# A recommendation tower on one core: six ring banks used in pairs, a new order of stages, one-hots built from SBUF, and the first ids spread by TensorE

**Trace summary.** How to read it: one execution, slowest core, us unless ns; L and a number is a source line. 1 busy time by engine, 2 the same in 40 slices (tenths; PEclk the granted TensorE clock), 3 DMA queues, 4 the chain that set the end, 5 groups by cost and what they waited for, 6 DMA issues and landing times.

```text
span 512.3 us, 14192 instructions
## 1 busy us (share of the span) xinstructions
PE 407.0 (79%) x6280; PEld 362.0 (71%) x6280; DVE 262.3 (51%) x323; ACT 208.9 (41%) x436; POOL 253.4 (49%) x265
## 2 busy tenths in 40 slices
PE   6697727767887799776979699786988678889977
PEld 5586616766876688765868598675978578787755
DVE  3589604655464645654455646555364654653220
ACT  3466302335342444344343554445243543437432
POOL 5767875552555545552555535553555525540000
PEclk9979956887899879897898969997898978999989
DMA  7993251231222232221323222221222212210000
GB/s 171 231 238 97 68 161 42 76 107 35 71 61 69 64 59 70 62 70 37 63 69 74 64 43 74 64 73 47 64 67 69 64 37 70 62 39 1 4 1 0
DMA packets 27972, 36.34 MB, mean 71 GB/s; under 512 B 9151, under 2 KB 21959, under 8 KB 27912
## 3 DMA queue, kind: packets, MB, share of 16 engines
q1 hardware_dynamic: 19704, 18.65, 14.5%
q0 software_dynamic: 8192, 16.79, 13.3%
q10 hardware_dynamic: 16, 0.01, 0.0%
HBM read 35.42 MB, written 0.01 MB: 69 GB/s over the span
## 4 chain that ended last, share of the span: by engine, by line
PE 74%; issue 13%; ACT 5%; DVE 4%; another core or an unknown queue 3%; DMA 1%; SPq 0%; ACTq 0%; DVEq 0%
PE ring L411 16%; PE ring L412 15%; PE gram L449 10%; PE ring L485 8%; PE ring L431 7%; PE ring L494 6%; PE ring L409 4%; PE ring L483 3%; DVE pairs_and_more L674 2%; PE ring L472 2%; ACT xt L567 2%; PE ring L461 2%; PE ring L503 1%; DVE onehot L651 1%
## 5 line engine op out<-in xcount | busy, mean ns | idle before, releaser
L359 POOL DMA_INDIRECT rows<-in_tbl,ids_all x256 | 247.9, 968 | 201.8 <-PE gram L449 125.7
L651 DVE TENSOR_TENSOR onehot<-idb,vrow 125x1024 fp32r<-125x1024 f32 x160 | 192.3, 1222 | 131.1 <-PE ring L412 49.2
L411 PE MATMUL ring<-onehot,table_hi 125*128 125x256 f32 x608 | 177.3, 323 | 25.9 <-issue 11.4
L412 PE MATMUL ring<-onehot,table_lo 125*128 125x256 f32 x608 | 165.0, 303 | 0.0
L411 PEld LDWEIGHTS ring<-onehot,table_hi 125*128 125x128 f32 x608 | 129.0, 212 | 33.0 <-issue 14.1
L412 PEld LDWEIGHTS ring<-onehot,table_lo 125*128 125x128 f32 x608 | 129.5, 213 | 0.9
L559 ACT COPY xt<-ring 128x256 f32<-128x256 f32 x80 | 54.3, 679 | 133.1 <-PE ring L412 59.0
L449 PE MATMUL gram<-xt 128*27 128x26 f32 x4096 | 56.6, 202 | 40.4 <-issue 39.6
L449 PEld LDWEIGHTS gram<-xt 128*27 128x27 f32 x4096 | 48.3, 115 | 50.9 <-issue 47.1
L567 ACT COPY xt<-ring 128x512 f32<-128x512 f32 (+1 forms) x56 | 51.4, 986 | 28.2 <-remote 19.6
L431 PE MATMUL ring<-ident,rows 128*128 128x128 f32 x256 | 38.7, 286 | 12.1 <-issue 8.5
(11 more groups left out here) (41 smaller groups left out, 212.6 us busy)
## 6 DMA issues: line engine op xcount, KB each, us to landing
ids_spread<-in_ids_t SPq DMA_DIRECT2D x70, 128.0 KB
rows<-in_tbl,ids_all POOLq DMA_INDIRECT x256
xt<-in_tbl SPq DMA_DIRECT2D x6, 448.0 KB
w<-in_tbl SPq DMA_DIRECT2D x3, 448.0 KB
rows<-in_ids_t SPq DMA_DIRECT2D x10, 128.0 KB, 5.0
dense<-in_r_dense_features SPq DMA_DIRECT2D x16, 64.0 KB
w<-in_W_top SPq DMA_DIRECT2D x4, 256.0 KB
w<-in_W_top SPq DMA_DIRECT2D x1, 512.0 KB
```

Of the source, the lines that this page charges most:

```text
L359: pool.indirect_dma_start(rows[:, i % ROWS, :], None, aps[f"tbl_{f}"], bass.IndirectOffsetOnAxis(ap=ids_all[:, k, f:f + 1].bitcast(U32), a ...
L411: pe.matmul(ps, table_hi[:, m, c * KC + k, :], chosen, start=first, stop=False)
L412: last = pe.matmul(ps, table_lo[:, m, c * KC + k, :], chosen, start=False, stop=final)
L651: dve.tensor_tensor(onehot[:, (CH * u + c) % SLOTS], idb[0:VP, u % 2, 0:BS].unsqueeze(1).to_broadcast([VP, KC, BS]), vrow[:, c * KC:(c + 1 ...
```

**Old kernel.**

| what | value |
|---|---|
| measured time | 520.44 us median of 3 runs (517.43 to 521.42) |
| the profiled execution's own time | 514.09 us, span 512.3 us |
| TensorE busy | 407.0 us, 79% of the span |
| VectorE, GpSimd, ScalarE busy | 262.3, 253.4, 208.9 us |
| granted TensorE clock, mean of the span | 0.893 |
| TensorE busy in 0:55, 55:110, 220:275 us | 41.62, 33.66, 43.83 of 55 us |
| one-hot on VectorE (L651) | 160 of 1222 ns |
| eviction of a lookup (L559) | 80 of 679 ns |
| chain that ended last | PE 74%, issue 13%, ACT 5%, DVE 4% |

**Reference program.**

```python
e = stack([tbl_f[ids[:, f]] for f in range(26)], axis=1)          # 2048 x 26 x 128, f32
c = concatenate([dense[:, None, :], e], axis=1)                   # 2048 x 27 x 128
inter = einsum('bfd,bgd->bfg', c, c)[:, triu_i, triu_j]           # 351 pairs of each sample
h = concatenate([dense, inter, dense], axis=1)                    # 2048 x 607
h = maximum(h @ W_top1 + b_top1, 0)                               # 512 wide
h = maximum(h @ W_top2 + b_top2, 0)                               # 256 wide
y = h @ W_top3                                                    # 2048 x 1
```

**Modification.** The two PSUM banks of converted ids go to the ring, which has six banks. Converted ids lie in SBUF instead, and each chunk of a one-hot matrix is built by four operations with a scalar for each partition in place of one with two broadcast operands. Lookups share a bank two by two (six units for ten tables), and so do the blocks of layer 1, of layer 2 and of the pairs. The order of the stages between the product steps is new. The ids of the first batch come in one transfer of 10 rows, are converted, and TensorE spreads them over the partitions through the ring; ten broadcast transfers of 128 KB are gone. The buffer of gathered rows has 41 places in place of 45.

```diff
-ROWS = 45
+ROWS = 41
-    RING = 4
+    RING = 6
+    UNITS = [(0, 1), (2, 3), (4,), (5, 6), (7,), (8, 9)]
...
         for n in range(NB):
+            first, last = n == 0, n == NB - 1
             yield "products", n, 0, 0
             yield from lookups(n + 1, 0)
             yield from layer("layer1", n - 1, 0)
-            yield from lookups(n + 1, 1)
-            yield from layer("layer1", n - 1, 1)
-            yield from lookups(n + 1, 2)
+            if first:
+                yield from lookups(n + 1, 1)
+            else:
+                yield from rows(n, 1, 0, 1)
 
             yield "products", n, 1, 0
-            if n == 0:
+            if first:
+                yield from lookups(n + 1, 2)
+                yield from rows(n, 1, 0, 1, 2, 3, 4)
+            else:
+                yield from rows(n, 1, 2, 3, 4)
+                yield from layer("layer1", n - 1, 1)
+                yield from lookups(n + 1, 1, 2)
+
+            yield "products", n, 2, 0
+            if not last:
+                yield from layer("layer2", n - 1, 0)
                 yield from lookups(n + 1, 3)
-            yield from rows(n, 1, 0, 1)
-            yield from layer("layer1", n - 1, 2)
-            if n > 0:
-                yield from lookups(n + 1, 3)
-            yield from rows(n, 1, 2, 3)
-            yield from layer("layer1", n - 1, 3)
-            yield from rows(n, 1, 4)
+                yield from layer("layer3", n - 1, 0)
+                yield from rows(n + 1, 0, 0, 1)
+
+            yield "products", n, 3, 0
+            if last:
+                yield from layer("layer2", n - 1, 0)
             yield from lookups(n + 1, 4)
-            if n == NB - 1:
-                yield from layer("layer2", n - 1, 0)
-
-            yield "products", n, 2, 0
+            yield from layer("unblock", n, 0, 1)
             yield from lookups(n + 1, 5)
-            if n < NB - 1:
-                yield from layer("layer2", n - 1, 0)
-            yield from lookups(n + 1, 6)
-            yield from layer("layer2", n - 1, 1)
-            yield from lookups(n + 1, 7)
-            if n < NB - 1:
-                yield from layer("layer3", n - 1, 0)
-
-            yield "products", n, 3, 0
-            if n == NB - 1:
-                yield from layer("layer3", n - 1, 0)
-            yield from lookups(n + 1, 8)
-            yield from layer("unblock", n, 0, 1)
-            yield from rows(n + 1, 0, 0, 1)
             yield from layer("unblock", n, 2, 3)
             yield from rows(n + 1, 0, 2, 3, 4)
-            yield from lookups(n + 1, 9)
-            yield from layer("pairs", n, 0, 1, 2)
-        yield from layer("layer1", NB - 1, 0, 1, 2, 3)
-        yield from layer("layer2", NB - 1, 0, 1)
+            if last:
+                yield from layer("layer3", n - 1, 0)
+            yield from layer("pairs", n, 0, 1)
+        yield from layer("layer1", NB - 1, 0, 1)
+        yield from layer("layer2", NB - 1, 0)
...
-        idb = ctx.enter_context(nc.psum_tensor("idb", [P, 2, 512], F32))
+        ids_float = sb("ids_float", [P, 2, BS])
...
+            sp.dma_start(first_ids_i, aps["ids_t"][:, 0:BS]).then_inc(first_ids_landed, 16)
             sp.dma_start(ids_all[:], ids.rearrange("(t p) f -> p t f", p=P)).then_inc(ids_landed, 16)
             for m in range(NL):
-                spread_ids(m)
                 load_raw(m)
...
+            def spread_first_ids(m):
...
+                ps = claim("first_ids", 0, m, 0)
+                pe.matmul(ps[0:VP, 0:BS], ident[0:NL, m:m + 1].to_broadcast([NL, VP]), first_ids, start=True,
+                          stop=True).then_inc(ring_filled, 1)
...
+                f0, f = 1 + NG + UNITS[unit][0], len(UNITS[unit])
+                act.copy(XT[:, n % 2, :, f0:f0 + f].rearrange("d s f -> d f s"),
+                         ps[:, 0:f * BS].rearrange("d (f s) -> d f s", f=f)).then_inc(left("lookup", n, unit, 0), 1)
...
-                act.activation(h_next[:, b, :], ps[:, 0:BS], ACT.Relu, bias=bias[:, b:b + 1]).then_inc(left(stage, n, b, 0), 1)
+                for i in range(2):
+                    block = 2 * b + i
+                    last = act.activation(h_next[:, block, :], ps[:, i * BS:(i + 1) * BS], ACT.Relu,
+                                          bias=bias[:, block:block + 1])
+                last.then_inc(left(stage, n, b, 0), 1)
...
-                    dve.tensor_tensor(onehot[:, (CH * u + c) % SLOTS],
-                                      idb[0:VP, u % 2, 0:BS].unsqueeze(1).to_broadcast([VP, KC, BS]),
-                                      vrow[:, c * KC:(c + 1) * KC].unsqueeze(2).to_broadcast([VP, KC, BS]),
-                                      ALU.is_equal).then_inc(onehot_ready, 1)
+                    for k in range(KC):
+                        row = vrow[:, c * KC + k:c * KC + k + 1]
+                        last = dve.tensor_scalar(onehot[:, (CH * u + c) % SLOTS, k], ids_float[0:VP, u % 2], row, None,
+                                                 ALU.is_equal)
+                    last.then_inc(onehot_ready, 1)
```

More of the change, by code:

```diff
@@ L65, in stages, with lookups @@
     def stages():
-        def lookups(n, *tables):
-            for m in tables:
+        def lookups(n, *units):
+            for unit in units:
                 if n < NB:
-                    yield "lookup", n, m, 0
+                    yield "lookup", n, unit, 0
         def rows(n, t, *groups):
@@ L76, in rows, with layer @@
                     yield "rows", n, t, g
-        def layer(stage, n, *blocks):
-            for b in blocks:
+        def layer(stage, n, *banks):
+            for b in banks:
                 if n >= 0:
                     yield stage, n, b, 0
[L83 to L87, removed]
+        for m in (0, 1, 2):
+            yield "first_ids", 0, m, 0
+        for unit, tables in enumerate(UNITS[:-1]):
+            yield from lookups(0, unit)
+            for m in tables:
+                if m + 3 < NL:
+                    yield "first_ids", 0, m + 3, 0
+        yield from rows(0, 0, 0, 1, 2, 3, 4)
+        yield from lookups(0, 5)
         for n in range(NB):
+            first, last = n == 0, n == NB - 1
             yield "products", n, 0, 0
@@ L132, in stages @@
+        yield from layer("layer1", NB - 1, 0, 1)
+        yield from layer("layer2", NB - 1, 0)
         yield from layer("layer3", NB - 1, 0)
-    RING_STAGES = ("rows", "lookup", "unblock", "pairs", "layer1", "layer2", "layer3")
+    RING_STAGES = ("first_ids", "rows", "lookup", "unblock", "pairs", "layer1", "layer2", "layer3")
     USE = {}
@@ L193, in build @@
         y_row = beside_pairs[:, 0:BS]
[L195 to L203, removed]
+        first_ids_i = pairs_and_more[0:NL, 0, 0:BS].bitcast(I32)
+        first_ids = pairs_and_more[0:NL, 1, 0:BS]
         W = KT * D
@@ L214, in build @@
         ring = ctx.enter_context(nc.psum_tensor("ring", [P, RING, 512], F32))
-        idb = ctx.enter_context(nc.psum_tensor("idb", [P, 2, 512], F32))
         gram = ctx.enter_context(nc.psum_tensor("gram", [P, 2, 512], F32))
         ids_landed = sem("ids_landed")
-        first_ids_landed = [sem(f"first_ids_landed{m}") for m in range(NL)]
+        first_ids_landed = sem("first_ids_landed")
+        first_ids_ready = sem("first_ids_ready")
         ids_spread_landed = [sem(f"ids_spread_landed{q}") for q in range(IDS_SLOTS)]
-        idb_ready = sem("idb_ready")
+        ids_float_ready = sem("ids_float_ready")
         rows_landed = [[sem(f"rows_landed{q}_{u}") for u in range(NG // GROUP)] for q in range(3)]
@@ L248, in lo_ready, with ids_ready, chunk_free @@
             return lo_by_vector, LO_ON_VECTOR.index(m) + 1
+        def ids_ready(u):
+            if u < NL:
+                place, count = emptied("first_ids", 0, u, 0)
+                return ring_emptied[place], count
+            return ids_float_ready, u - NL + 1
+        def chunk_free(u, c):
+            n, m = divmod(u, NL)
+            unit = next(i for i, tables in enumerate(UNITS) if m in tables)
+            if c == CH - 1 and m == UNITS[unit][-1]:
+                return ring_filled, filled("lookup", n, unit, 0)
+            return chunk_used, CH * u + c + 1 - (n * len(UNITS) + unit)
         def product_views(s):
@@ L269, in spread_ids @@
                 if u >= NL + IDS_SLOTS:
-                    sp.wait_ge(idb_ready, u - IDS_SLOTS + 1)
+                    sp.wait_ge(*ids_ready(u - IDS_SLOTS))
                 n, m = divmod(u, NL)
[L273 to L276, removed]
+                src = aps["ids_t"][m:m + 1, n * BS:(n + 1) * BS].to_broadcast([P, BS])
+                sp.dma_start(ids_spread[:, (u - NL) % IDS_SLOTS], src).then_inc(ids_spread_landed[(u - NL) % IDS_SLOTS], 16)
             def load_raw(m):
@@ L288, in load_dense @@
                     dense_landed[k % 2], 16)
+            sp.dma_start(first_ids_i, aps["ids_t"][:, 0:BS]).then_inc(first_ids_landed, 16)
```

(166 more changed lines are left out.)

**Estimate beforehand.** TensorE was taken to bound the steady batches, busy 82%, the rest mostly waits for ring banks or layer evictions and late product steps. Sum: 520 - 17 (waits and clock) - 5 (start) + 1 (end) = 499 us, range 478 to 514.

**Outcome.** The changed kernel took 538.48 us (median of 10 runs, 528.86 to 543.08) beside 518.68 us for the kernel before, 1.038 times as long. The change makes the kernel slower by 2 to 4%, where 499 us were forecast.

What follows compares the result with a forecast made beforehand.

Steps and rivals of the forecast that it cites:

- Ring waits counted as gain: Steady batches: about 21 us of TensorE waits on unblocking and layer 2, plus 8 us of clock; 60% gained, 17 us.
- Half-clock stretches: After long gaps matmuls follow at 0.21 us, later 0.12; each gap costs about 1.5 us more, some 8 us.
- The start (5 us): Without the 128 KB id broadcasts, ten tables come about 7 us earlier; gathers on GpSimd hold part back, so 5 us.
- The end (1 us): At the kernel's end, pairing adds about 1 us before layer 2.
- The way to slower that was named: Four one-hot operations take no less than one of 1.22 us; lookups in a row wait 0.5 us+ per table: 525 us.

**Why the prediction was wrong.**

**The main cause.** The change traded waits for banks of the ring for waits of lookups for one-hots. It sets two or three tables in a row, and there are three one-hot slots, buffers of one chunk each, which hold one and a half tables. VectorE can fill a slot again only when it learns that TensorE has read it; in the case followed through the trace, it started 4.1 us after the recorded end of the matmul. Between 110 and 440 us lookups waited 15.6 us for one-hots and 11.1 us without a named releaser, where before they waited 3.6 us without a named releaser and none for one-hots. With a fourth slot (and 33 row places instead of 41) the changed kernel took 535.3 us in place of 547.9 on one chip, 0.985 (0.9675 to 1.0024) of the kernel before in place of 1.0215 (1.0119 to 1.0311), and its lookups waited 20.4 us less; on another chip it had 0.9912 (0.9865 to 0.9959) of that kernel's time. One slot gives back as much as the whole loss.

**Ring waits counted as gain: this is the step that failed.** The prediction took 21 us of waits for banks and for layer 2's activation, added 8 us of half clock behind them, and counted 60% as gained, 17 us. The waits did vanish, but others came, and from the first product step of the second batch to that of the eighth the kernel took 363.1 us in place of 344.9: 18.2 us lost in place of 17 gained. Between 110 and 440 us TensorE waited 62.7 us in all after the change and 58.4 us before. The banks alone show why: with six banks and one-hots from SBUF, but the old order, the kernel took 519.59 us, a ratio of 1.0008 (0.9957 to 1.006). Its waits in that stretch added up to 58.5 us. A bank held up TensorE because its consumer began late; with more banks TensorE ran on to the next stage that hangs on a late consumer. There the row copies of VectorE cost 10.1 us in place of the 10.3 us of its unblocking.

**Half-clock stretches.** That a gap is followed by matmuls at 0.21 instead of 0.12 us was right, and is seen behind the new gaps as well. As the gaps did not go, nothing came back: the mean granted clock was 0.893 before and 0.879 after. In the six batches just named TensorE was busy 296.4 us in place of 286.5 with as many matmuls, at a granted clock of 0.89 in place of 0.91. That is 9.9 of the 18.2 us, and the waits are the other 8.3; what lowered the clock was not tried apart from the waits. The Trainium skill, "TensorE: Matmul & The Clock Gate", section "What's actually happening", has two levels, 1.2 and 2.4 GHz, with activity deciding between them; the trace agrees, with 0.21 us per matmul at a granted clock of 0.50 behind a gap, and 0.12 us at 1.00 later.

**The start (5 us).** The prediction had all ten tables converted earlier. Three were, 2.2 us apart instead of 3.5. But the spread ids now come through the ring behind lookups, and ScalarE stood 14.92 us for those of the fourth table, 10.1 of them after TensorE's recorded end. The tenth table was converted 7.5 us later than before, and the first product step of the second batch came 3.9 us later: a loss in place of the 5 us. The ten small spreadings took 7.0 us of TensorE's own time, but they stand in the order between the lookups, and what waits for their ids learns late of their end.

**The end (1 us).** This term was about right: behind the first product step of the eighth batch the kernel took 1.9 us longer.

**The way to slower that was named** was that four one-hot operations take no less than the single one, so that lookups in a row wait: 525 us. Its place was right, and so was its condition in the main: four took 1.12 to 1.41 us, most often 1.14, the single one 1.22. The mechanism was not. With half of the one-hot operations left out of the changed kernel the ratio was 1.0273 (1.0213 to 1.0334), against 1.0283 for the whole change: little gained, as it would be if the slots still came back late. A chance of 0.08 for slower was much too small for a change that set work closer to what it waits for.

**What stays open.** With the old order, a bank for each lookup and the rest of the change the kernel had 0.9982 (0.9936 to 1.0028) of the time of the kernel before on one chip and 1.0101 (0.9924 to 1.0279) on another, though its lookups still waited 19.9 us for one-hots on the first of them; with the new order and a bank for each lookup it had 1.0162 (1.0033 to 1.0292). How the loss splits between the order, the shared banks of lookups and the start isn't settled. Nor is it why VectorE and ScalarE start so long after the recorded end of what they wait for.

**What to carry to other kernels.**

A wait for a buffer names the place where a late consumer is felt, not a sum to be had: before counting it, look where the producer would wait next if it had the buffer. When work of one kind is put together, count the buffers of its input for the whole run of it, with the time until the one who fills them learns that one is free, not only the time to fill one. And take the old kernel's time on the same chip, beside the new one's: here it differed by 4% from chip to chip, more than the change.

**What the runs showed of the hardware.**

Engines that wait for TensorE can start well after the recorded end of its matmuls: 4.1 us in the changed kernel's fifth batch, 10.1 us at its start, and in the kernel before too. Its timeline in the fifth batch:

```profile
345.85 1.01 PE L461 MATMUL ring<-ident,A 128*128 128x128 f32 x7 [0.43 <-issue]
...
351.87 1.49 DVE L674 COPY pairs_and_more<-ring 64x32 f32<-64x32 f32 x8 [3.82 <-PE ring L431]
```

VectorE copies what the seven transposes wrote 5.0 us after their recorded end (346.86), though it had been idle for 3.82 us. Whether the matmuls end later than recorded or the signal of their end travels late, no run here shows. The Trainium skill, "Perfetto Trace Analysis", section "Tensor Engine Instruction (MATMUL, LD_WEIGHTS)", says that the end of a matmul in a profile is computed from its size and not observed; the trace does not contradict this, and the start of the consumer is the number to read.

Four one-hot operations of 256 columns took 1.12 us at the shortest and most often 1.14 us, one of 1,024 columns 1.22 us. The Trainium skill, "VectorE: DVE Perf Modes", section "The perf-mode tier table (the rule you actually need)", gives a one-source f32 operation from SBUF to SBUF twice the rate of a two-source one. Here little of this is seen in the sum over four short operations; whether it is the rate or a fixed cost of each was not tried, and the single operation read its ids from PSUM.

The kernel before took 516.31, 536.76 and 538.28 us on three chips.
